# Node sums of layer 0: messages as the stationary matrix, the one-hot moving

### What does this kernel compute?

```python
# layer 0
e = edge_attr @ W_edge + b_edge                 # (200000, 128) @ (128, 256)
msg = relu(x[src] + e)
agg = segment_sum(msg, dst, num_segments=6250)
h = (1.0 + eps) * x + agg
h = relu(h @ W1 + b1) @ W2 + b2
h = relu((h - mean(h, 0)) * rsqrt(var(h, 0) + 1e-5) * gamma + beta)
x = layernorm(x + h)
# layer 1: z = x @ W, scores per edge, softmax over the edges of each dst,
# out = segment_sum(alpha * z[src], dst); x = layernorm(x + out)
```

### What does the change do?

The messages become the stationary matrix, in two halves of 128 features, and the one-hot moves with 128 columns; so the sum of a window lands with features in the partitions, in two banks of its own for each parity of the group. The copy by ScalarE and the turn by TensorE are left out, VectorE adds from the two banks, one group earlier than before, and `LAG` is 2. The iota that the one-hot is compared with moves to unused columns of the sum banks.

```diff
@@ -63,7 +63,7 @@
 ES_LIMIT = 19.0
 NEG_NEAR = -40.0
 PARTS = 3
-LAG = 3
+LAG = 2
 WEIGHT_LOADS = 6
 
 
@@ -229,7 +229,7 @@
         psum = ctx.enter_context(nc.psum_tensor("psum", [P, 8, 512], F32))
         banks = [psum[:, n, :] for n in range(8)]
         agg_ps, turn_ps = banks[4], banks[5]
-        iota_turn = [banks[n][:, 512 - WIN:512] for n in (6, 7)]
+        iota_turn = [banks[n][:, WIN:2 * WIN] for n in (4, 6)]
         iota_ps, expo_ps = banks[1][:, 0:WIN], banks[1][:, WIN:WIN + J * HEADS]
 
 
@@ -971,26 +971,16 @@
                 if b == 0:
                     pe.wait_ge(layer0.onehot_ready, g + 1)
                     if not early:
-                        pe.wait_ge(layer0.agg_copied, g - 1)
+                        pe.wait_ge(layer0.group_done, g - 1)
                 pe.wait_ge(layer0.msg_ready, 2 * g + b + 1)
                 for j in range(4 * b, 4 * b + 4):
-                    last = pe.matmul(banks[4 + u % 2][:, 0:D], onehot[:, u % 2, j, :], rows[:, u, j, 0:D],
-                                     start=(j == 0), stop=(j == J - 1))
-                return last
-
-            def turn_window(u, g, early):
-                pe.wait_ge(layer0.agg_copied, g + 1)
-                if not early:
-                    pe.wait_ge(layer0.group_done, g - 1)
-                for k in range(HALF):
-                    last = pe.transpose(banks[6 + u % 2][:, k * WIN:(k + 1) * WIN], agg_sb[:, k * P:(k + 1) * P],
-                                        ident[:, :])
+                    for k in range(HALF):
+                        last = pe.matmul(banks[4 + 2 * (u % 2) + k][:, 0:WIN], rows[:, u, j, k * P:(k + 1) * P],
+                                         onehot[:, u % 2, j, :], start=(j == 0), stop=(j == J - 1))
                 return last
 
             def body(i, u, g):
                 n = g if first_round(i) else GROUPS
-                if n >= 3:
-                    turn_window((u - 3) % RING, g - 3, n < 5)
                 if n >= 2:
                     sum_half((u - 2) % RING, g - 2, 1, n < 4)
                 edge_products(i, u, g, 0).then_inc(half_done, 1)
@@ -1032,12 +1022,9 @@
             pe.wait_ge(const_in, 16 * WEIGHT_LOADS)
             c0 = rounds(pe, body, finish_nodes)
             u = lambda g: g % RING
-            turn_window(u(GROUPS - 3), GROUPS - 3, False)
             sum_half(u(GROUPS - 2), GROUPS - 2, 1, False).then_inc(half_done, 1)
-            sum_half(u(GROUPS - 1), GROUPS - 1, 0, False).then_inc(half_done, 1)
-            turn_window(u(GROUPS - 2), GROUPS - 2, False).then_inc(half_done, 1)
+            sum_half(u(GROUPS - 1), GROUPS - 1, 0, False)
             sum_half(u(GROUPS - 1), GROUPS - 1, 1, False).then_inc(half_done, 1)
-            turn_window(u(GROUPS - 1), GROUPS - 1, False).then_inc(half_done, 1)
             pe.wait_ge(added, 2 * GROUPS)
             with pe.If(c0 > 0):
                 second_product(c0 - 1)
@@ -1049,15 +1036,10 @@
                 half = rows[:, u, 4 * b:4 * b + 4, 0:D]
                 act.activation(half, half, ACT.Relu).then_inc(layer0.msg_ready, 1)
 
-            def copy_window(u, g, halves):
-                act.wait_ge(half_done, halves)
-                act.copy(agg_sb[:, 0:D], banks[4 + u % 2][:, 0:D]).then_inc(layer0.agg_copied, 1)
-
             def body(i, u, g):
                 relu(u, g, 0)
-                if not (first_round(i) and g < 2):
-                    copy_window((u - 2) % RING, g - 2, 2 * g + 1)
                 relu(u, g, 1)
+
             def first_relu(c):
                 for k in range(HALF):
                     act.wait_ge(a_pe1, 2 * c + k + 1)
@@ -1087,8 +1069,6 @@
             act.sem_inc(a_act2, 1)
             act.sem_inc(a_pe2, 1)
             c0 = rounds(act, body, finish_nodes)
-            copy_window((GROUPS - 2) % RING, GROUPS - 2, 2 * GROUPS + 1)
-            copy_window((GROUPS - 1) % RING, GROUPS - 1, 2 * GROUPS + 4)
             with act.If(c0 > 0):
                 act.reg_mov(before, c0 - 1)
                 second_bias(act.snap(before, min_val=0, max_val=CHUNKS - 2))
@@ -1108,7 +1088,7 @@
                 n = J
                 here = dst_off[:, bass.ds(g, 1), 0:n].rearrange("p g j -> p (g j)")
                 dve.tensor_tensor(onehot[:, u % 2, 0:n, :], here.unsqueeze(2).to_broadcast([P, n, WIN]),
-                                  iota_turn[(u + 1) % 2].unsqueeze(1).to_broadcast([P, n, WIN]),
+                                  iota_turn[u % 2].unsqueeze(1).to_broadcast([P, n, WIN]),
                                   ALU.is_equal).then_inc(layer0.onehot_ready, 1)
 
             def add_window(u, g, halves):
@@ -1116,15 +1096,15 @@
                 at = bass.ds(base, WIN)
                 dve.wait_ge(half_done, halves)
                 dve.tensor_tensor(acc[:, :, at], acc[:, :, at],
-                                  banks[6 + u % 2][:, 0:HALF * WIN].rearrange("p (k n) -> p k n", k=HALF), ALU.add)
+                                  psum[:, 4 + 2 * (u % 2):6 + 2 * (u % 2), 0:WIN], ALU.add)
                 dve.drain().then_inc(layer0.group_done, 1)
 
             def body(i, u, g):
                 dve.wait_ge(layer0.rows_in[u], 16 * J * (i + 1))
                 add_edges(i, u, g, 0)
                 make_onehot(u, g)
-                if not (first_round(i) and g < 3):
-                    add_window((u - 3) % RING, g - 3, 2 * g + 1)
+                if not (first_round(i) and g < 2):
+                    add_window((u - 2) % RING, g - 2, 2 * g + 1)
                 add_edges(i, u, g, 1)
             prev = dve.alloc_register("prev_chunk_single")
 
@@ -1161,10 +1141,9 @@
                 dve.tensor_copy(iota_turn[n], iota[:, :])
             step()
             c0 = rounds(dve, body, finish_nodes)
-            add_window((GROUPS - 3) % RING, GROUPS - 3, 2 * GROUPS + 1)
+            add_window((GROUPS - 2) % RING, GROUPS - 2, 2 * GROUPS + 1)
             earlier_statistics(c0, 2)
-            add_window((GROUPS - 2) % RING, GROUPS - 2, 2 * GROUPS + 3)
-            add_window((GROUPS - 1) % RING, GROUPS - 1, 2 * GROUPS + 5)
+            add_window((GROUPS - 1) % RING, GROUPS - 1, 2 * GROUPS + 2)
             last_nodes(dve, finish_last, c0)
             dve.wait_ge(a_act2, CHUNKS + 1)
             statistics(CHUNKS - 1, TAIL)
```

### What did one profiled run look like?

The page is one execution under the profiler, slowest core; times in us unless marked ns, Lnnn a source line. Parts: engine busy times, 40 slices in busy tenths (PEclk is TensorE's granted clock), DMA queues, the critical chain, the costliest instruction groups (busy, mean ns, idle before and its releaser), DMA issues.

```text
span 4085.8 us, 52922 instructions
## 1 busy us (share of the span) xinstructions
PE 3036.6 (74%) x13596; PEld 2338.6 (57%) x13597; DVE 2237.8 (55%) x4481; ACT 782.9 (19%) x1498; POOL 3024.1 (74%) x3229
## 2 busy tenths in 40 slices
PE   6888888888888888889866566666666666666666
PEld 5666666666667666767645444444454444444444
DVE  5433334434343443444566666676776777777777
ACT  2222222222222222222420000010110111111211
POOL 7777777777777777777467777777777777777775
PEclk9999999999999999999977877777778777887787
DMA  5555555555555555555365555555555555555554
GB/s 181 160 158 157 157 155 160 164 158 160 154 166 162 159 161 159 167 155 168 108 167 161 159 158 158 158 162 158 166 162 159 162 162 162 162 164 166 161 166 121
DMA packets 321267, 650.03 MB, mean 159 GB/s; under 512 B 149823, under 2 KB 170537, under 8 KB 321225
## 3 DMA queue, kind: packets, MB, share of 16 engines
q0 software_dynamic: 150272, 413.00, 35.9%
q1 hardware_dynamic: 164681, 230.37, 18.3%
q10 hardware_dynamic: 6272, 6.19, 0.5%
HBM read 636.22 MB, written 13.08 MB: 159 GB/s over the span
## 4 chain that ended last, share of the span: by engine, by line
POOL 24%; PE 23%; issue 17%; DMA 15%; DVEq 9%; DVE 8%; ACT 3%; ACTq 1%; POOLq 0%; SPq 0%
POOL rows L407 24%; PE psum L977 8%; PE psum L966 8%; DMA rows<-in_x,idx 7%; DMA rows<-z_tab,idx 7%; DVEq L831 4%; DVE rows L1104 3%; PE psum L963 2%; PE psum L986 1%; PE psum L667 1%; DVEq L827 1%; PE psum L1005 1%; DVEq L1120 1%; DVE rows L901 1%; ACT agg_sb L1054 1%
## 5 line engine op out<-in xcount | busy, mean ns | idle before, releaser
L407 POOL DMA_INDIRECT rows<-z_tab,idx x1568 | 1497.4, 955 | 479.9 <-issue 452.1
L407 POOL DMA_INDIRECT rows<-in_x,idx x1568 | 1489.6, 950 | 488.9 <-issue 444.3
L1104 DVE TENSOR_TENSOR rows<-rows,psum 128x1024 f32<-128x1024 f32 x392 | 478.6, 1221 | 1165.2 <-DMA rows<-in_x,idx 850.3
L667 PE MATMUL psum<-rows,onehot 128*128 128x260 f32 x3136 | 1049.4, 507 | 40.9 <-issue 40.6
L667 PEld LDWEIGHTS psum<-rows,onehot 128*128 128x128 f32 x3136 | 798.5, 261 | 223.6 <-issue 49.3
L966 PE MATMUL psum<-weights,edge_room 128*128 128x256 f32 x3136 | 809.5, 381 | 0.0
L977 PE MATMUL psum<-rows,onehot 128*128 128x256 f32 x3136 | 751.8, 383 | 0.0
L1050 ACT ACTIVATE rows<-rows 128x1024 f32<-128x1024 f32 x392 | 414.3, 1057 | 1459.3 <-DVE rows L1104 1459.3
L966 PEld LDWEIGHTS psum<-weights,edge_room 128*128 128x128 f32 x3136 | 599.8, 191 | 156.2 <-issue 3.1
L977 PEld LDWEIGHTS psum<-rows,onehot 128*128 128x128 f32 x3136 | 586.7, 192 | 73.1
L901 DVE TENSOR_TENSOR rows<-rows,psum 128x1024 f32<-128x1024 f32 x392 | 460.7, 1216 | 77.4 <-ACT psum L761 77.4
(11 more groups left out here) (155 smaller groups left out, 1654.3 us busy)
## 6 DMA issues: line engine op xcount, KB each, us to landing
dst_t<-in_dst_jp SPq DMA_DIRECT2D x197, 512.0 KB
edge_room<-in_edge_t SPq DMA_DIRECT2D x196, 512.0 KB, 4.0
rows<-in_x,idx POOLq DMA_INDIRECT x1568, 2.8
rows<-z_tab,idx POOLq DMA_INDIRECT x1568
z_tab<-edge_room SPq DMA_DIRECT2D x14, 455.0 KB, 6.8
idx<-in_src_idx SPq DMA_DIRECT2D x392, 4.0 KB, 1.6
dst_t<-in_x_t SPq DMA_DIRECT2D x14, 448.0 KB, 5.7
rows<-in_x_t SPq DMA_DIRECT2D x14, 448.0 KB, 5.8
```

The costliest lines, as they stand in the source:

```text
L407: nc.gpsimd.indirect_dma_start(rows[0:count, u, j, 0:width], None, table, bass.IndirectOffsetOnAxis(ap=idx[0:count, u, j:j + 1], axis=0)). ...
L667: last = pe.matmul(agg_ps[0:WIN, 0:width], onehot[:, hot, j, :], rows[:, u, j, 0:width], start=(j == 0), stop=(j == J - 1))
L1104: dve.tensor_tensor(half, half, psum[:, 2 * b:2 * b + 2, :].rearrange("p b (j d) -> p (b j) d", j=2), ALU.add).then_inc(added, 1)
```

### How fast was the old version?

| | before |
|---|---|
| median of three runs | 4092.76 us |
| profiled execution, its own time | 4087.62 us |
| its span | 4085.8 us |
| mean granted TensorE clock | 0.885 |
| TensorE products, busy | 3036.6 us (74%) |
| VectorE, busy | 2237.8 us (55%) |
| ScalarE, busy | 782.9 us (19%) |
| GpSimd, busy | 3024.1 us (74%) |

### What was predicted before the run?

GpSimd's gathers were taken to bound layer 0. About 1.5 us at its end and perhaps 0.5 us from a shorter backlog, with node blocks hardly moved, took 4092.8 us to 4090.8 us, range 4085.5 to 4101.

### Faster or slower?

The edit hardly moved the run time (+0.3%).

| | before | after |
|---|---|---|
| median (12 runs each, measured together) | 4094.01 us | 4105.67 us |
| lowest to highest | 4092.18 to 4095.34 us | 4101.04 to 4110.38 us |
| ratio after / before | | 1.003, 95% interval 1.0021 to 1.0038 |
| profiled execution, its span | 4085.8 us | 4100.9 us |
| mean granted TensorE clock | 0.885 | 0.867 |

The account below looks back on a forecast made before the run.

Parts of the forecast that it names:

- GpSimd's gathers pace layer 0: Layer 0, 200 to 1900 us: 1353 gathers of 1.257 us fill the stretch; waits for TensorE only 36.4 us.
- sixteen narrow products take what eight wide ones took: TensorE, each group: sixteen products of 128 columns take about 1.75 us, what eight of 256 columns take now.
- two transposes go: TensorE, each group: two transposes leave, about 0.22 us, along with ScalarE's copy of 353 ns.
- the end of layer 0 gains about 1.5 us by the missing last copy and turn: After layer 0's last gather: last copy, last turn and two turns between the sums before it leave, about 1.5 us.
- a shorter backlog: End of layer 0: less TensorE work left over after the node blocks, perhaps 0.5 us more gained.
- TensorE's work inside the loop is mostly off the path: Layer 0's loop: TensorE's work hardly delays the gathers; at most 3 us of real waiting can go.
- The way to the other side that the prediction named: Layer 0: weight loads not hidden, sixteen products 3.1 us, later backlog, near 4104 us; slower by over 0.2% given 0.14.

Follow-up runs that it names:

- the two kernels with the clock mended: Changed kernel with the second half sum held until the next relu, ratio 1.0003; changed kernel with 7 extra products before each node block, ratio 1.0002.
- the overlong filler: Changed kernel with 14 extra products of 256 columns before the wait at each node block's head in the loop: 4091.87 us, ratio 1.001.
- the short filler: Changed kernel with 7 extra products before the wait at each node block's head in the loop: 4087.34 us, ratio 1.0002.

### Why was the prediction wrong?

It said 4090.8 us, 2 us less than before, and the change cost about 12 us (ratio 1.003). Point by point:

- That GpSimd's gathers pace layer 0, and that what they wait for TensorE is hardly more than the 0.3 us that always stand between two gathers: right, and it is why the page looked safe. But it bounds only what can be gained. The gathers have little slack behind a node block, so a block that ends some 2 us later reaches them. In the stretch from 700 to 1950 us GpSimd did 994 instructions before and 982 after.
- That sixteen narrow products take what eight wide ones took, and that two transposes go: right. A group in backlog takes TensorE 7.88 us, 7.99 before. Only the size was half of the true one: 1.75 us a group was said, but each product has two records, and it was 2 times 1.89 us before and 2 times 1.95 us after. The error falls out of the comparison.
- That the end of layer 0 gains about 1.5 us by the missing last copy and turn, and perhaps 0.5 us by a shorter backlog: GpSimd's wait there went from 18.70 to 17.22 us, so the first term is there and no more. In the traces of the two kernels with the clock mended it went to 15.9 us, 2.8 us less.
- The step that failed is "TensorE's work inside the loop is mostly off the path", together with the price of that work at the clock of before. It asked only how much work goes, not what its going does to the place of the idle time. **The main cause of the loss:** the turn had waited for a copy that stands behind the relu of the next rows, and so had kept the second half of each sum behind their landing. Freed of it, TensorE does the half sum early and then idles in one piece right ahead of each of twelve node blocks, 3.9 us in ten of them and some 2.2 us in two, where it was 0.7 us. Its clock falls to 1.2 GHz, and the block's second product takes 5.0 to 5.9 us instead of 3.3 us, some 26 us in all twelve. At the next edge product some 1.9 us of it are left in each block, about 22 us in all, and 15.6 us arrived at the gathers (their waits rose from 11.4 to 27.0 us). The end gave 1.5 us back. That the rest was taken up by the slack of the four buffers fits, but was not shown.
- What shows it: with the half sum held back until the next relu, nothing else, the ratio fell from 1.003 to 1.0003 (0.9994 to 1.0012). With useless products of 3 us put into the gap, it fell to 1.0002 (0.9993 to 1.0011), the second products again taking 3.3 us. In the kernel before, with only the half sum moved ahead of the turn, the gap grew to 2.4 us, six of eleven blocks ran their second product at half clock, and the ratio rose to 1.0022 (1.0012 to 1.0032). There the gathers were late behind each of the six slow blocks and behind none of the five others, with the same order and the same gap: it is the clock that costs. With LAG put back to 3 alone it stayed at 1.0033 (1.0021 to 1.0045).
- The way to the other side that the prediction named, weight loads that can't hide behind 128 columns, with 4104 us, came near the measured time (4105.67 us) by accident. It wanted a group to take TensorE 9.1 us instead of 8.0 us; measured were 7.88 us and 7.99 us.
- No saving of the change is left to see in the two kernels where the clock is repaired: their intervals reach from 3 us faster to 5 us slower, and cannot resolve the 2 or 3 us of the end.

The Trainium skill, "TensorE: Matmul & The Clock Gate", section "HAM oscillation — how this bites in real kernels", describes this: an engine that waits long enough between bursts has its clock cut to half and begins the next burst slow, though the work is the same. The trace agrees: behind its ten gaps of 3.9 us the second products took 5.0 to 5.9 us instead of 3.3 us. A prediction had to draw the single gaps and what follows each of them; the busy share was the same 8 to 9 tenths in both kernels.

### What carries over to other kernels?

Taking work off an engine that isn't the bottleneck also takes off the waits that came with it, and so moves its idle time. Before pricing such a change, draw where TensorE's idle pieces will lie and how long each is. Here pieces of 0.6 to 1.1 us cost nothing, and one of 3.9 us right ahead of a burst that others wait for made that burst 1.5 to 1.8 times as long. If the gap cannot be moved, hold some independent work back so that it falls into or behind the gap, here by a wait one step later (ratio 1.0003 instead of 1.003).

### What did the runs show of the hardware?

- How often the clock was at half in the product that follows a gap of TensorE: behind 3.9 to 4.1 us in 19 of 19 blocks (the changed kernel, and the same with LAG 3), behind 2.2 to 2.5 us in 10 of 15 (those two, and the kernel before with the order changed), behind 0.6 to 1.1 us in none of 34 (the kernel before, the one with the sum held back, and the one with 3 us of filler).
- The length of the gap alone does not decide. Behind the idle 3.0 us at the end of a block the half sum ran at full speed in six of eleven blocks of the kernel before, in two of eleven with the sum held back, and in none of the changed kernel. What tells them apart was not found out.
- A float32 product stands in the records as two, each with two cycles of 2.4 GHz per column (256 columns, 213 ns), four cycles per column together; a float32 transpose is one record of 0.11 us for 128 columns. The Trainium skill, "FP8 and Floating Point Precision", section "TensorE Precision Notes", gives four passes for true FP32, which agrees. A plan of filler work that took one record for one product was wrong by two.
- Where a gather was late behind a node block, the next one, always the second of its group of eight, was often late as well, and the profile shows no wait for it. In the changed kernel this second one came 1.88 us after the first seven times, instead of 0.3 us; these are 11 of the 27.0 us of waits. With LAG 3 it did so six times, with the overlong filler and with the order changed five times each, with the short filler once. It is no child of the change: in the kernel before the second gather of a group was late three times too (1.74 to 1.84 us), with the sum held back four times (1.5 us) and with the short filler three times more (1.5 to 1.6 us), each behind a first gather that was on time. What it is was not found out.
